# Second attention: queries and keys projected transposed, their halves exchanged by DMA

## The chip, the cores and the metric

The kernel runs on one core of one Trainium2 chip. The metric is the device time of one execution in microseconds, the median of the runs shown. The trace is one execution taken by the hardware profiler on that core.

## What is computed

Six blocks in a row on x of shape (4, 512, 256), each with a layer norm ahead and a residual: a mixture of experts, a latent attention, the mixture again, a gated feed-forward layer with 2:4 sparsity, a second attention, and the feed-forward layer again. The change lies in the second attention alone:

```python
x = (h - mu) * rsqrt(var + EPS) * ln_g + ln_b        # h is already a layer norm of the stream
q = (x @ wq.T + bq).reshape(b, s, 16, 128)           # k and v likewise
q, k = rope(q), rope(k)                              # q*cos + concat(-q[64:], q[:64])*sin
attn = softmax(causal(q @ k.T / sqrt(128)))
return (attn @ v).reshape(b, s, 2048) @ wo.T + bo + residual
```

with 4 batches of 512 tokens, 16 heads of 128 and a model width of 256.

## The kernel before, in words

All engines have their own instruction stream; waits on semaphores are written out by hand, and the order of the work is that of the code. The second attention is the function `mha` (from line 1636). Every value that a matmul reads is kept as a rounded high part and a low part (`_hi`, `_lo`), and `mm3` (line 59, matmuls on lines 61 to 63) makes a product of three matmuls: high by high, high by low, low by high. ACT makes the high part while it empties a bank of PSUM, and DVE or POOL subtracts to get the low part.

**The stage's start.** The weights lie in memory as the model has them. `Turn` (line 118) transposes them on TensorE (line 144), ACT takes the high part (line 150) and DVE the low part (line 161). Parts q and k are loaded during the block before (`Weights.load_ahead`), v and o when a slot comes free. `LayerNorm.dve_stats` and `pool` norm the tokens of all four batches, and `dve_again` and `pool_again` make the scale of the second norm, as h is itself normed.

**One head, step `n`.** `project` (line 1778) makes, for each of four groups of 128 tokens, a bank of 384 columns: tokens on the partitions, and the query, key and value of one head side by side. A fourth kind of matmul (line 1790) adds the biases of query and key from a matrix `chosen` that POOL makes for each head. ACT copies the bank to `raw` (`take`, line 1874) and the values to `v_hi` (line 1879). The rotary embedding is made in this layout, where the two halves of a head lie side by side along the free axis: DVE makes the product with the sine (line 1951), with the halves exchanged by a negative stride, POOL the product with the cosine (line 1930) and the sum (line 1932), four of each; POOL also makes the low part of the values (line 1935). `turn_qk` (line 1793, transposes on line 1797) then transposes queries and keys, eight transposes, and ACT and DVE split them (lines 1884, 1955 and 1958).

**The core of attention** is class `Core` (line 991), unchanged: scores of 512, 384 and 128, and 256 columns in three parts (line 1035 adds the causal mask), row maxima on DVE (line 1041), Exp on ACT (line 1050), normalisation on DVE (lines 1057 and 1061), ten transposes of the attention matrix on TensorE (line 1074), its split on ACT (line 1082) and DVE (line 1088), the product with the values (line 1098), and the output projection (`pe_project`, lines 61 to 63 with split weights for the first twelve heads, line 1165 with unsplit ones for the last four).

**The order.** `all_heads` (line 1170) runs a loop of four heads three times and then four written-out heads with the special cases of a batch's end; around it is a loop over three batches and the last batch. In step `n` TensorE transposes the attention matrix of head `n`, makes the scores of `n + 1`, the value product of `n`, and projects `n + 3`. So work for four heads is under way at a time. At a boundary of two batches DVE norms the next batch (`normal`, line 1960) at the end of step 12, and TensorE transposes it in step 13.

Of the kernel before, what the change touches and what calls it, by code (L numbers as in the profile page):

```python
# [13 lines left out]
F32 = mybir.dt.float32  # L14
F32R = mybir.dt.float32r
# [5 lines left out]
P = 128  # L21
# [142 lines left out]
class LayerNorm:  # L164


    def __init__(self, nc, ctx, name, c):
# [5 lines left out]
        self.apart, self.mean, self.var_eps, self.rstd, self.again = (  # L173
            sb(n, [P, NT]) for n in ("apart", "mean", "var_eps", "rstd", "again"))
# [28 lines left out]

    def dve_again(self, dve):

        dve.wait_ge(self.inv, B)
        dve.tensor_tensor(self.again[:], self.rstd[:], self.rstd[:], ALU.mult).then_inc(self.sum, 1)
        dve.wait_ge(self.sum, NT + 4)
        dve.tensor_tensor(self.again[:], self.again[:], self.apart[:], ALU.mult).then_inc(self.sum, 1)
        dve.wait_ge(self.sum, NT + 5)  # L210
        dve.tensor_scalar(self.again[:], self.again[:], 1.0 / D, LN_EPS, ALU.mult, ALU.add).then_inc(self.sum, 1)

    def pool_again(self, pool):
        pool.wait_ge(self.sum, NT + 6)
        for b in range(B):
            tiles = slice(b * TB, (b + 1) * TB)
            pool.tensor_tensor(self.again[:, tiles], self.again[:, tiles], self.c.minus_half[:, 0:TB], ALU.pow)
# [58 lines left out]
class Turned:  # L276
# [3 lines left out]
    def __init__(self, nc, ctx, name, c, banks, scaled=None):  # L280
        sb = lambda n, s, d=F32: ctx.enter_context(nc.sbuf_tensor(f"{name}_{n}", s, d))
        self.c, self.banks, self.scaled, self.whole = c, banks, scaled, None
        self.xn = sb("xn", [P, TB, D])
        self.xT = [sb("xT_hi", [P, KD, S], F32R), sb("xT_lo", [P, KD, S], F32R)]
# [31 lines left out]
def setup(nc, c, x_in, weights):  # L316

    with ExitStack() as ctx:
        made = nc.alloc_semaphore("constants_made")
        shaped = nc.alloc_semaphore("constants_shaped")  # L320
        causal = ctx.enter_context(nc.sbuf_tensor("causal", [P, 2, P], F32))
        c.x_loaded = [nc.alloc_semaphore(f"x_loaded{b}") for b in range(B)]
        with nc.Block() as block:
# [12 lines left out]
            def _(pool):  # L336
# [3 lines left out]
                pool.memset(c.ones2[:], 1.0).then_inc(made, 1)  # L340
# [8 lines left out]
            def _(dve):  # L349
# [3 lines left out]
                dve.tensor_copy(c.ones2_r[:], c.ones2[:])  # L353
# [1270 lines left out]

def mha_weights(w):

    def place(self):
        self.slot = [self.sb("qk"[i], f"slot{i}", [P, H, D]) for i in range(2)]
        self.o = self.slot[1][:].rearrange("p h d -> p (h d)").rearrange("p (k r) -> p k r", k=KD)
        for i, m in enumerate("qkv"):  # L1630
            self.loads[m] = [(self.slot[i % 2][:], w["w" + m].rearrange("(h p) d -> p h d", p=P))]
# [477 lines left out]
```

## Time and profile before

| | |
|---|---|
| median of 3 runs | 2446.02 us (2437.67 to 2446.62) |
| the profiled execution | 2439.19 us |
| its span | 2437.5 us |
| TensorE busy over the span | 2243.6 us, 92% |
| DVE, ACT, POOL busy | 1752.0 (72%), 1285.2 (53%), 883.4 us (36%) |
| mean granted clock of TensorE | 0.956 |

The busy shares are means over six blocks with different limits. The second attention runs from about 1368 us to 2248 us of the span. A duration in the timeline is that of one instruction, or of several in a row that are merged (x8); instructions of one engine can overlap, above all matmuls, so that the distance of two starts says what one costs in a row.

### The profile page before, as it was taken

To read this page: it belongs to the slowest core of one execution; us is meant where nothing else is said; L and a number is where in the kernel's file an instruction comes from. 1 tells how busy PE (TensorE), PEld (TensorE's weight loads), DVE (VectorE), ACT (ScalarE), POOL (GpSimd) and SP (SyncE) were. 2 spreads that over 40 slices of the span, in tenths; PEclk is the share of its full clock that TensorE was granted. 3 is DMA by queue.
4 is the path that set the end of the run, shared out by engine and by line. 5 is a ranking of instruction groups with operands and counts; after the bars stand their busy time and mean duration, and the time that the engine had idled before them with its cause. 6 is when DMAs were issued, how large, how long until landed. Compare 5 with 4: busy or idle time off the path is not lost. (4 is left out here: it accounts for less than half of the span.)

```text
span 2437.5 us, 42358 instructions
## 1 busy us (share of the span) xinstructions
PE 2243.6 (92%) x14214; PEld 2051.8 (84%) x14214; DVE 1752.0 (72%) x3649; ACT 1285.2 (53%) x2998; POOL 883.4 (36%) x1090
## 2 busy tenths in 40 slices
PE   7999978999999979999889689999999999998796
PEld 6888767989898968888678679989989998997686
DVE  6544546888788877444588768878877887886785
ACT  4333256767676764332344456656655665664452
POOL 3100013323232313000044456656655665664344
PEclk9999888999999988999899889999999999999898
DMA  5000220000000001000200200000000000000001
GB/s 178 1 0 0 58 74 11 0 11 0 11 0 0 0 36 62 1 0 0 70 1 1 79 1 0 0 1 0 0 0 1 0 0 0 1 0 31 22 1 35
DMA packets 28545, 41.95 MB, mean 17 GB/s; under 512 B 10850, under 2 KB 25572, under 8 KB 26084
## 3 DMA queue, kind: packets, MB, share of 16 engines
q1 hardware_dynamic: 28452, 40.78, 5.0%
q8 instruction: 50, 0.82, 0.1%
q14 instruction: 43, 0.35, 0.0%
HBM read 35.01 MB, written 2.10 MB: 15 GB/s over the span
## 5 line engine op out<-in xcount | busy, mean ns | idle before, releaser
L1930 POOL TENSOR_TENSOR mha_raw<-mha_raw,mha_cos 128x256 f32<-128x256 f32 x256 | 202.2, 790 | 102.0 <-DVE mha_part L1951 102.0
L527 ACT ACTIVATE moe_silu<-bank 128x512 f32<-128x512 f32 x112 | 67.2, 600 | 322.2 <-PE bank L63 322.2
L608 DVE TENSOR_TENSOR moe_h<-moe_silu,bank 128x512 f32<-128x512 f32 x112 | 77.0, 688 | 199.2 <-ACT moe_silu L527 198.5
L1874 ACT ACTIVATE mha_raw<-bank 128x384 f32<-128x384 f32 x256 | 123.0, 491 | 161.1 <-PE bank L1790 101.2
L1932 POOL TENSOR_TENSOR mha_raw<-mha_raw,mha_part 128x256 f32<-128x256 f32 x256 | 199.2, 778 | 20.1
L1951 DVE TENSOR_TENSOR mha_part<-mha_raw,mha_sin 128x256 f32<-128x256 f32 x256 | 142.5, 574 | 77.2 <-ACT mha_raw L1874 76.4
L61 PE MATMUL bank<-mha_wqkv_hi,mha_xT_hi 128*128 (+1 forms) x512 | 180.6, 353 | 2.9 <-DVE mha_xT_lo L310 1.6
L1515 POOL TENSOR_TENSOR mla_q_sin<-mla_q,mla_sin 128x128 f32<-128x128 f32 x128 | 56.1, 459 | 349.5 <-ACT mla_q L1443 349.5
L61 PE MATMUL bank<-moe_xT_hi,moe_w_hi 128*128 128x512 f32 x448 | 180.7, 403 | 0.0
L62 PE MATMUL bank<-moe_xT_lo,moe_w_hi 128*128 128x512 f32 x448 | 179.5, 401 | 0.0
L63 PE MATMUL bank<-moe_xT_hi,moe_lo 128*128 128x512 f32 x448 | 178.2, 398 | 0.0
L63 PE MATMUL bank<-mha_wqkv_hi,mha_xT_lo 128*128 (+1 forms) x512 | 173.1, 338 | 0.0
L62 PE MATMUL bank<-mha_wqkv_lo,mha_xT_hi 128*128 (+1 forms) x512 | 173.0, 338 | 0.0
L1061 DVE TENSOR_SCALAR mha_core_p<-mha_core_p,mha_core_inv 128x512 f32<-128x512 f32 (+3 forms) x256 | 162.0, 653 | 6.8
L1050 ACT ACTIVATE mha_core_p<-bank,mha_core_neg_max 128x512 f32<-128x512 f32 (+3 forms) x256 | 134.7, 530 | 58.9 <-DVE mha_core_neg_max L1041 58.9
L1050 ACT ACTIVATE mla_core_p<-bank,mla_core_neg_max 128x512 f32<-128x512 f32 (+3 forms) x256 | 134.3, 527 | 49.6 <-DVE mla_core_neg_max L1041 49.6
L1088 DVE TENSOR_TENSOR mla_core_pT_lo<-bank,mla_core_pT_hi 128x384 fp32r<-128x384 f32 (+1 forms) x192 | 114.9, 599 | 61.0 <-ACT mla_core_pT_hi L1082 60.4
L1935 POOL TENSOR_TENSOR mha_v_lo<-mha_raw,mha_v_hi 128x512 fp32r<-128x512 f32 x64 | 82.5, 1289 | 203.4 <-ACT mha_v_hi L1879 203.4
L879 POOL TENSOR_TENSOR ffn_h_lo<-ffn_h,ffn_h_hi 128x512 fp32r<-128x512 f32 x64 | 102.4, 1630 | 133.9 <-ACT ffn_h_hi L833 133.9
L1082 ACT ACTIVATE mla_core_pT_hi<-bank 128x384 fp32r<-128x384 f32 (+1 forms) x192 | 101.0, 526 | 92.7 <-PE bank L1074 92.5
L61 PE MATMUL bank<-moe_w_hi,moe_h_hi 128*128 128x256 f32 x448 | 129.0, 288 | 5.2 <-DVE moe_h_lo L618 5.2
L1041 DVE TENSOR_REDUCE mla_core_neg_max<-bank 128x1 f32<-128x512 f32 (+3 forms) x256 | 118.5, 484 | 14.9 <-PE bank L1035 8.3
(321 smaller groups left out, 7952.8 us busy)
## 6 DMA issues: line engine op xcount, KB each, us to landing
moe_nat<-in_L_ffn_tiles SPq DMA_DIRECT2D x4, 1536.0 KB, 12.7
moe_nat<-in_L_ffn_tiles SPq DMA_DIRECT2D x4, 1152.0 KB, 9.7
mla_batch<-mla_down SPq DMA_DIRECT2D x4, 640.0 KB, 3.2
x<-in_L_attn_hidden_states SPq DMA_DIRECT2D x4, 512.0 KB, 8.2
mla_nat_o<-in_L_attn_w_o SPq DMA_DIRECT2D x1, 2048.0 KB, 10.4
ffn_nat_g<-in_L_ffn_w_gate SPq DMA_DIRECT2D x2, 1024.0 KB, 7.7
ffn_nat_u<-in_L_ffn_w_up SPq DMA_DIRECT2D x2, 1024.0 KB, 10.0
ffn_nat_d<-in_L_ffn_w_down SPq DMA_DIRECT2D x2, 1024.0 KB, 12.7
```

Of the source, the lines that this page charges most:

```text
L61: pe.matmul(out, w[0], x[0], start=start, stop=False, skip_group_check=True)
L62: pe.matmul(out, w[0], x[1], start=False, stop=False, skip_group_check=True)
L63: return pe.matmul(out, w[1], x[0], start=False, stop=stop, skip_group_check=True)
L879: pool.tensor_tensor(hs[q][1][:, j, :], h[q][:, j, :], hs[q][0][:, j, :].bitcast(F32), ALU.subtract).then_inc(s_lo, 1)
L1041: last = dve.tensor_reduce(self.neg_max[:, i:i + 1], self.score(i), AX_X, ALU.max, negate=True)
L1050: last = act.activation(self.row(i), self.score(i), ACT.Exp, bias=self.neg_max[:, i:i + 1], scale=1.0, accum_out=self.sum[:, i:i + 1])
L1061: last = dve.tensor_scalar(self.row(i), self.row(i), self.inv[:, i:i + 1], None, ALU.mult)
L1088: dve.tensor_tensor(self.pT[1][:, col:col + width], self.turn_bank[part][:, 0:width], self.pT[0][:, col:col + width].bitcast(F32), ALU.sub ...
L1874: act.activation(raw[:, t, :], t_bank[t][:, 0:W3], ACT.Copy).then_inc(s_raw, 1)
L1930: pool.tensor_tensor(mine, mine, cos[:, t, :].unsqueeze(1).broadcast_to([P, 2, DK]), ALU.mult).then_inc(s_cos, 1)
L1932: pool.tensor_tensor(raw[:, t, 0:QK], raw[:, t, 0:QK], part[:, t, :], ALU.add).then_inc(s_qk, 1)
L1951: dve.tensor_tensor(four(part[:, t, :]), four(raw[:, t, 0:QK])[:, :, ::-1, :], table, ALU.mult).then_inc(s_sin, 1)
```

## The change

The host lays the weights out by pairs of heads (`mha_pairs`), already transposed: for each of eight pairs 2048 columns, namely query and key weights of both heads, values of both, output of both. They are loaded pair by pair, five pairs during the block before. No weight is transposed on TensorE. ACT and DVE split each pair in two pieces of 896 columns: pairs 0 and 1 in the run-in, the others one piece per head in the first twelve heads of the first batch. The output weights of odd heads stay unsplit.

Queries and keys are projected transposed: the weights are the stationary side, the tokens the moving one, and a bank of 512 columns has the 128 values of a head on the partitions. ACT adds the bias as it copies the bank to `raw`. The two halves of a head now lie on different partitions; SP exchanges them with two transfers for the keys and two for the queries of each head, in a loop of 64 rounds, into `swapped`. POOL multiplies `swapped` by the sine, DVE `raw` by the cosine once the exchange has landed, and DVE adds. ACT and DVE split from `raw` in SBUF instead of from a bank. The values of a pair are projected together in two jobs of a bank each (two groups of tokens, 256 columns), one job per head; ACT and DVE split them from the bank. The norm is made by a new class `Twice`: batch by batch, with both scales folded into one ACT instruction per tile, and DVE brings the stream itself up to date afterwards (`dve_keep`). The sixteen heads of a batch are written out (`mha_heads`), with a loop over the two middle batches.

```diff
 def mha_weights(w):
-        for i, m in enumerate("qkv"):
-            self.loads[m] = [(self.slot[i % 2][:], w["w" + m].rearrange("(h p) d -> p h d", p=P))]
+        for p in range(PAIRS):
+            self.loads[str(p)] = [(self.nat[:, PAIRS - 1 - p, :], w["pairs"][:, p * PAIR:(p + 1) * PAIR])]
...
             @block.sync
             def _(sp):
+                for p in range(PAIRS):
+                    weights.load(sp, str(p))
+                with sp.Fori(0, B * H) as n:
+                    for i in range(2):
+                        sp.wait_ge(s_raw, n * 2 + i + 1)
+                        for (a0, a1), (b0, b1) in (HALVES, HALVES[::-1]):
+                            sp.dma_start(swapped[a0:a1, i, :], raw[b0:b1, i, :]).then_inc(s_swapped[i], 16)
...
             @block.tensor
-                        for k in range(KD):
-                            mm3(pe, t_bank[t][:, 0:W3], x.k(k, slice(t * P, (t + 1) * P)),
-                                [y[:, k, bass.ds(h * W3, W3)] for y in wqkv], k == 0, False)
-                        pe.matmul(t_bank[t][:, 0:QK], chosen[:], bqk[:], start=False, stop=True,
-                                  skip_group_check=True).then_inc(s_proj, 1)
-                def turn_qk(n):
+                def project(p, u, i):
+                    for k in range(KD):
+                        last = mm3(pe, qk_bank[i][:], [of_pair(y, p, first + k * P, P) for y in (w_hi, w_lo)], x.k(k), k == 0, k == KD - 1)
+                def project_values(p, i):
+                    for t in range(2):
+                        for k in range(KD):
+                            last = mm3(pe, v_bank[:, t * D:(t + 1) * D], x.k(k, slice((2 * i + t) * P, (2 * i + t + 1) * P)),
+                                       [of_pair(y, p, V_AT + k * D, D) for y in (w_hi, w_lo)], t == 0 and k == 0, k == KD - 1)
...
                 def step(n, b, head, pair, u, tail, first, last):
+                    if left > 2:
+                        pe.wait_ge(s_raw, n * 2 + 5)
                     core.pe_turn(pe, n, 0)
...
+                    pe.wait_ge(s_v_lo, n + 2 + (1 if tail == H - 3 else 0) - (1 if left == 1 else 0))
                     core.pe_turn(pe, n, 2)
...
                     core.pe_values(pe, n, u)
+                        project(pair(3), u + 3, 0)
                     if left > 1:
                         core.pe_scores(pe, n + 1, 2)
+                    if left > 3:
+                        project(pair(3), u + 3, 1)
+                    project_out()
+                    next_values()
...
             @block.scalar
+                def take_raw(n, head, earlier=True):
+                        act.wait_ge(s_proj, n * 2 + i + 1)
+                        if earlier:
+                            act.wait_ge(s_qk_lo, n * 2 + i - 1)
+                        act.activation(raw[:, i, :], qk_bank[i][:], ACT.Identity, bias=bias_of[i][:, head:head + 1], scale=1.0).then_inc(s_raw, 1)
...
             @block.gpsimd
-                        pool.tensor_tensor(mine, mine, cos[:, t, :].unsqueeze(1).broadcast_to([P, 2, DK]), ALU.mult).then_inc(s_cos, 1)
-                        pool.tensor_tensor(raw[:, t, 0:QK], raw[:, t, 0:QK], part[:, t, :], ALU.add).then_inc(s_qk, 1)
+                def turn(n):
+                    for i in range(2):
+                        pool.wait_ge(s_swapped[i], n * 32 + 32)
+                        pool.tensor_tensor(swapped[:, i, :], swapped[:, i, :], sin[:], ALU.mult).then_inc(s_sin, 1)
...
             @block.vector
-                        dve.tensor_tensor(four(part[:, t, :]), four(raw[:, t, 0:QK])[:, :, ::-1, :], table, ALU.mult).then_inc(s_sin, 1)
+                def turn_by(n, i):
+                    dve.wait_ge(s_raw, n * 2 + i + 1)
+                    dve.wait_ge(s_swapped[i], n * 32 + 32)
+                    dve.tensor_tensor(raw[:, i, :], raw[:, i, :], cos[:], ALU.mult).then_inc(s_cos, 1)
+                def turned(n):
+                        dve.tensor_tensor(raw[:, i, :], raw[:, i, :], swapped[:, i, :], ALU.add).then_inc(s_rot, 1)
...
                     core.dve_pT(dve, n, 0)
                     core.dve_pT(dve, n, 1)
+                    if left > 2:
+                        turn_by(n + 2, 0)
                     if left > 1:
                         core.dve_max(dve, n + 1, 0)
                     core.dve_pT(dve, n, 2)
+                    if left > 2:
+                        turn_by(n + 2, 1)
+                    if first and tail is None:
+                        split(n + 4, pair(4), u % 2)
                     if left > 1:
                         core.dve_max(dve, n + 1, 1)
                         core.dve_norm(dve, n + 1, 0)
+                    if left > 2:
+                        turned(n + 2)
                     if left > 1:
                         core.dve_max(dve, n + 1, 2)
-                    if tail is None:
+                    if u % 2 == 0:
...
                     if left > 2:
                         low_qk(n + 2)
...
+                        low_values(n + 2, (u // 2 + 1) % 2, u % 2)
```

## Rows read from the trace of the kernel before

**Rows 1.** The page: the span.

```profile
span 2437.5 us, 42358 instructions
```

**Rows 2.** Windows: stretch and length, busy us of PE, PEld, DVE, ACT, POOL, then clock, DMA.

```profile
1700.00:1750.00 50.00, 50.00 (x352) 48.85 (x352) 42.02 (x91) 31.71 (x80) 31.83 (x41) 1.00 0.00 0
```

**Rows 3.** Timeline of TensorE in one head: start, us, engine, line, out and in.

```profile
1700.01 1.06 PE L1797 MATMUL bank<-ident,mha_raw 128*128 128x128 f32 x8
...
1700.82 0.42 PE L61 MATMUL bank<-mha_wqkv_hi,mha_xT_hi 128*128 x1
...
1701.78 0.34 PE L63 MATMUL bank<-mha_wqkv_hi,mha_xT_lo 128*128 x1
...
1701.95 0.28 PE L1790 MATMUL bank<-mha_bqk,mha_chosen 128*128 128x256 f32 x1
...
1702.07 0.27 PE L61 MATMUL bank<-mha_wo_hi,mha_core_oT_hi 128*128 x1
...
1710.74 0.40 PE L1098 MATMUL bank<-mha_core_pT_lo,mha_v_hi 128*128 128x512 f32 x1
...
1710.97 0.39 PE L1098 MATMUL bank<-mha_core_pT_hi,mha_v_lo 128*128 128x512 f32 x1
...
1712.21 1.09 PE L1797 MATMUL bank<-ident,mha_raw 128*128 128x128 f32 x8
```

**Rows 4.** Timeline of TensorE: output projection with unsplit weights.

```profile
1624.85 1.89 PE L1165 MATMUL bank<-mha_wo_last,mha_core_oT_whole 128*128 128x256 f32 x8
```

**Rows 5.** DVE by line and shape: count, busy us, mean ns; 1690 to 1790, then first attention.

```profile
L1951 DVE TENSOR_TENSOR mha_part<-mha_raw,mha_sin 128x256 f32<-128x256 f32 x32 | 17.6, 570 | 9.4 <-ACT mha_raw L1874 9.4
L1061 DVE TENSOR_SCALAR mha_core_p<-mha_core_p,mha_core_inv 128x384 f32<-128x384 f32 x9 | 9.9, 1101 | 0.3
...
L1061 DVE TENSOR_SCALAR mha_core_p<-mha_core_p,mha_core_inv 128x512 f32<-128x512 f32 x8 | 7.9, 987 | 0.3
...
L1061 DVE TENSOR_SCALAR mla_core_p<-mla_core_p,mla_core_inv 128x512 f32<-128x512 f32 x6 | 2.9, 487 | 0.2
```

**Rows 6.** The value split's mean on POOL; then DVE and POOL at the same time.

```profile
L1935 POOL TENSOR_TENSOR mha_v_lo<-mha_raw,mha_v_hi 128x512 fp32r<-128x512 f32 x64 | 82.5, 1289 | 203.4 <-ACT mha_v_hi L1879 203.4
...
1706.55 0.43 DVE L1951 TENSOR_TENSOR mha_part<-mha_raw,mha_sin 128x256 f32<-128x256 f32 x1 [0.67 <-ACT mha_raw L1874]
1706.56 1.01 POOL L1932 TENSOR_TENSOR mha_raw<-mha_raw,mha_part 128x256 f32<-128x256 f32 x1
...
1707.54 0.73 POOL L1930 TENSOR_TENSOR mha_raw<-mha_raw,mha_cos 128x256 f32<-128x256 f32 x1
...
1707.72 0.83 DVE L1951 TENSOR_TENSOR mha_part<-mha_raw,mha_sin 128x256 f32<-128x256 f32 x1 [0.74 <-ACT mha_raw L1874]
```

**Rows 7.** Instructions of 512 columns with SBUF inputs: DVE (timeline), ACT (by line).

```profile
1406.77 0.69 DVE L310 TENSOR_TENSOR mha_xT_lo<-mha_part,mha_xT_hi 128x512 fp32r<-128x512 f32 x1 [2.68 <-ACT mha_xT_hi L304]
...
L1879 ACT ACTIVATE mha_v_hi<-mha_raw 128x512 fp32r<-128x512 f32 x9 | 5.9, 653 | 0.0
```

**Rows 8.** A transfer from SBUF to SBUF: issue to landing (page), and the issue itself.

```profile
mla_batch<-mla_down SPq DMA_DIRECT2D x4, 640.0 KB, 3.2
...
373.12 0.52 SPq L1332 DMA_DIRECT2D mla_batch<-mla_down  x1
```

**Rows 9.** Timelines: the stage's start, and the like norm of an earlier block.

```profile
1368.42 5.35 PE L144 MATMUL bank<-ident,mha_nat_slot 128*128 128x128 f32 x24 [4.07 <-PEq L2049]
...
1404.14 1.97 PE L290 MATMUL bank<-ident,mha_xn 128*128 128x128 f32 x8 [5.04 <-DVE mha_xn L1968]
...
1408.84 0.69 PE L61 MATMUL bank<-mha_wqkv_hi,mha_xT_hi 128*128 128x384 f32 x1 [1.58 <-DVE mha_xT_lo L310]
...
1440.32 0.22 PE L1098 MATMUL bank<-mha_core_pT_hi,mha_v_hi 128*128 128x128 f32 x1
...
907.90 1.34 DVE L244 BATCH_NORM_STATS2 moe_ln_stats<-x 128x6 f32<-128x256 f32 x4
...
912.08 2.07 ACT L273 ACTIVATE moe_xn<-x,moe_ln_shift,moe_ln_rstd 128x256 f32<-128x256 f32 x4 [3.07 <-POOL moe_ln_shift L266]
```

**Rows 10.** Waits from 1440 to 2200: total us, times, longest.

```profile
PE bank L1098 <- DVE mha_core_pT_lo L1088: 16.1, 5, 4.8
```

More of the change, by code:

```diff
@@ L1636, in mha, with mha_heads, batch @@
+def mha_heads(eng, step):
+    def batch(b, first, last):
+        for h in range(H):
+            step(b * H + h, b, lambda k, h=h: (h + k) % H, lambda k, h=h: (h + k) // 2 % PAIRS, h % AHEAD,
+                 h if h >= H - AHEAD else None, first, last)
+    batch(0, True, False)
+    with eng.Fori(1, B - 1) as b:
+        batch(b, False, False)
+    batch(B - 1, False, True)
 def mha(nc, c, name, a, weights, following):
     w = {k[len("L1_attn_"):]: v for k, v in a.items() if k.startswith("L1_attn_")}
-    W3 = 3 * DK
@@ new lines, in _, with step @@
+                pe.wait_ge(s_v_lo, 1)
+                project_values(0, 1)
+                for i in range(2):
+                    pe.wait_ge(s_raw, i + 1)
+                    project(0, 1, i)
+                pe.wait_ge(s_qk_lo, 2)
+                for part in range(3):
+                    core.pe_scores(pe, 0, part)
+                pe.wait_ge(s_w_lo, 4)
+                for i in range(2):
+                    pe.wait_ge(s_raw, 2 + i + 1)
+                    project(1, 2, i)
+                def step(n, b, head, pair, u, tail, first, last):
@@ L1862, in step @@
                         core.pe_clear(pe, bo[:])
[L1864 removed]
+                mha_heads(pe, step)
             @block.scalar
             def _(act):
[L1868 to L1874 removed]
@@ new lines, in normal @@
+                def normal(b, rows):
+                    ln.act_normal(act, b, lambda t: xn[:, t, :], rows)
+                weights.wait(act, "0")
+                for i in range(2):
+                    split(0, i)
+                normal(0, lambda t: c.x[:, t, :])
+                act.wait_ge(s_small, 16 * SMALL)
+                x.act(act, 0)
+                take_raw(0, 0, False)
+                for i in range(2):
+                    take_values(i, 0, i)
+                weights.wait(act, "1")
@@ L1894, in _, with step @@
+                for i in range(2):
+                    split(1, i)
+                take_qk(0)
+                take_raw(1, 1)
+                for part in range(3):
+                    core.act_exp(act, 0, part)
+                for p in range(2, PAIRS):
+                    weights.wait(act, str(p))
                 take_qk(1)
-                take(2)
-                def step(n, b, h, pair, u, tail, last):
+                take_raw(2, 2)
+                def step(n, b, head, pair, u, tail, first, last):
@@ L1980, in _, with step @@
+                turned(1)
                 low_qk(1)
-                rope(2)
-                def step(n, b, h, pair, u, tail, last):
+                for b in range(1, B):
+                    ln.dve_again(dve, b)
+                def step(n, b, head, pair, u, tail, first, last):
                     left = H - tail if last and tail is not None else H
```

471 lines of the change are left out of this document (219 added, 252 removed).

## The prediction

> **What bounds the kernel now.** I read the table of windows first, because the share over the whole span mixes six stages. The span is 2437.5 us [rows 1] and the profiled execution 2439.2 us; the runs shown have a median of 2446.0 us, 0.3% more, and one of them is at 2437.7, so the sum below is made against 2439.2. In a window inside the second attention TensorE is busy for 50.00 of 50 us at full granted clock, DVE for 42.02, ACT for 31.71 and POOL for 31.83 [rows 2]. Then the timeline of one head on TensorE: its eight transposes of the rotated queries and keys start at 1700.01 and those of the next head at 1712.21, so a head takes 12.20 us, with nothing idle in it [rows 3]. There are 64 heads in this stage (16 in each of 4 batches), some 780 us. TensorE sets the pace there; every other engine has slack. So two questions decide: how much TensorE work leaves a head, and which engine is next when it has left.
>
> **TensorE per head.** Three things change. The eight transposes go: 1700.01 to 1700.82 is 0.81 us [rows 3]. The four bias matmuls L1790 go (ACT adds the bias as it empties the bank): 0.12 us each from start to start, 0.47 in all [rows 3]. The projection was 24 matmuls of 384 columns at 0.17 us, 4.2 us; it becomes 12 of 512 columns (0.23 us, as the two L1098 rows show) and 12 of 256 columns (0.12 us, as the bias matmul shows), 2.76 + 1.42 = 4.2 us [rows 3]. That is equal: the columns are the same. 12.20 - 0.81 - 0.47 = 10.92 us. One thing is added: odd heads now use the unsplit output weights, as only the last four of sixteen did. That costs four matmuls in eight passes, 1.89 us with an overlap of some 0.17 at the end [rows 4], against 12 x 0.12 = 1.42: +0.3 us on half of the heads instead of a quarter. The mean goes from 12.27 to 11.07 us, and TensorE alone would give 1.2 x 64 = 77 us.
>
> **DVE per head.** It is at 42.02/50 of 12.20, that is 10.25 us [rows 2]. Out go four rotary products of 0.57, 2.28 us [rows 5], and 0.15 for the output split of which a head in four is spared. Also out go the times that the normalisation now waits behind POOL: the 512-column scaling takes 0.99 us here and 0.49 in the first attention, the 384-column one 1.10 here and can't need more than 0.49 alone, together 1.1 us [rows 5]. POOL's split of the values (1.29 us [rows 6]) and its rotary work at that point of the head disappear. In come two cosine products, two sums and the low half of the values, five instructions on 128x512. The nearest row, with both inputs in SBUF, is 0.69 us [rows 7]; instructions in a row overlap a little, so I take 0.65, 3.25 in all. 10.25 - 2.28 - 0.15 - 1.1 + 3.25 = 10.0 us.
> The Trainium skill (VectorE: DVE Perf Modes, the section on the TRN2 errata) has a table by which an SBUF operation costs 58 cycles plus its columns at 0.96 GHz; that makes an estimate of 0.59 us each, a head shorter by 0.3 us and a total lower by 19 us. The row stays the price here.
>
> **What DVE waits for.** First, the last row maximum must be followed by an Exp and then by the copy of the rotated keys on ACT before DVE can form their low half: two ACT instructions of at most 0.65 us [rows 7], 1.3 us, in which DVE does the output split (0.69) on even heads only: 0.95 us on average. Second, the sine product on POOL. The trace shows that POOL and DVE exclude each other when DVE has two SBUF inputs: a 256-column product that DVE starts 0.18 us after a POOL product takes 0.83 us, to just behind that one's end; and a POOL sum started 0.01 us after a DVE product takes 1.01 us in place of 0.7, so whoever starts first goes first [rows 6]. The two sine products have the shape of the values' split, 1.29 us each [rows 6]. When do they run? ACT empties a key bank when the low keys are formed; SP then issues two transfers of 64 partitions. A transfer between SBUF places of 640 KB landed 3.2 us after issue, and one issue holds SP for 0.52 us [rows 8]. These are 128 KB. The bounds are 0.5 and 3.2; I take 2.0, nearer to the row of the same kind. So the keys land 0.5 + 2.0 + some 0.2 = 2.7 us after they are taken. DVE in this time does the low queries, two normalisations, the low values and two splits of the attention matrix, 3.3 us of its work, and then comes to the cosine product. POOL is thus 0.6 us into the sine product and DVE waits for the remaining 0.65 us. The second product mostly clears. 10.0 + 0.95 + 0.65 = 11.6, of which some 0.1 overlaps; **I take 11.5 us a head**, more than TensorE's 11.07: DVE is the next bound, with bounds of 11.07 and 12.9 (POOL first in full, both times). 64 x (12.27 - 11.5) = **-49 us**.
>
> **The start of the stage.** All weight transposes go (the host lays the weights out). Before, the stage opened at 1368.42 and the first projection came at 1408.84 [rows 9]. After, only batch 0 has to be normed. The like chain elsewhere, from statistics to four normed tiles, is 907.90 to 914.15, 6.25 us; the second norm adds at most the part behind the statistics, 912.08 - 907.90 - 1.34 = 2.84; from transposes to projection it is 1404.14 to 1408.84, 4.70 [rows 9]. 1368.42 + 13.8 = 1382.2, 26.6 us earlier. The weight splits of pair 0 lie beside it. Then the run-in: from first projection to first value product took 31.5 us [rows 9]. Now the statistics of three more batches (1.34 us each for the reading [rows 9], and six small instructions) stand on DVE ahead of the first maxima, and each head's keys make the trip by DMA, while POOL's eight rotary operations are gone: between 0 and +8, I take +4. **-23 us**.
>
> **The first batch** splits one piece of 896 columns per head, for 12 heads, on ACT and DVE: 0.69 x 896/512 = 1.2 us on DVE at most [rows 7]. With DVE as the bound it shows, 12 x 1.0 = **+12 us** (0 if TensorE still covers it).
>
> **The three batch boundaries** now stall TensorE for up to 4.8 us on DVE's splits, because the norm of the next batch stands ahead of them [rows 10]. ACT takes half of it; but two value jobs follow each other through one bank there. From -14 to +14; I take 0.
>
> The loads of three more weight pairs pass on SP ahead of the first swaps and are over by the time of the run-in; if not, the first swap is some us later, once. 64 trips of the SP loop at four issues of 0.52 are 2.1 us of 11.5: no bound. **Sum:** -49 - 23 + 12 + 0 = -60: 2439.2 - 60 = 2379 us.
>
> **Rivals.** (a) TensorE stays the bound: DVE's waits overlap so well that a head takes 11.07 us. For it: DVE's work without waits is 10.0. Against: a 0.65 wait at a fixed place in every head. 2439 - 77 - 23 + 4 = 2343 us. (b) POOL goes first more often, DVE waits a full 1.29 for one product and half of one for the other, 12.1 us a head: 2439 - 11 - 11 = 2417 us. For it: DVE and POOL are released by the same landing. Against: in the row with nearly equal starts, DVE was in front. (c) Slower: the swaps are late. Up to a landing of 2.6 us DVE does not wait for them; beyond, it waits at the cosine product with the maxima, and through them Exp and scores, queued behind it. Then it no longer meets POOL, so a head is 10.85 plus the wait, and the change loses its whole gain when that is 12.4, at a landing of 4.2 us. At 5 us a head is 13.25: +63 - 11 = +52, 2491 us. Against: five times the bytes landed in 3.2 [rows 8]; for it: four dependent transfers per head on one queue, which no row shows.
>
> **How the numbers follow.** Forecast 0.50, (a) 0.18, (b) 0.20, (c) 0.12. The likeliest gives 2379. Its own range, with splits from 0 to +14, boundaries +-14 and run-in +-4, is 2355 to 2403. With (a) and most of (b) the range is 2335 to 2432; what is left out is (c), the far end of (b) and boundaries that go well together with (a). About 0.5% (12 us) is what a measurement of this kernel can tell from no change. Faster by more than that: the forecast, (a) and six tenths of (b), 0.80; within it the rest of (b) and little of (c), 0.10; slower 0.10.
>
> **What would show it.** In the timeline of a middle head, TensorE should show some 0.4 us of idle time ahead of the transposes of the attention matrix, released by DVE's normalisation; a head of 11.5 us; DVE busy for 45 of 50 us in a window; cosine products at a mean of some 1.0 us against 0.69, sums at 0.69; swaps landing in about 2 us; the first projection near 1382; heads of the first batch longer by 1 us. Wrong, if DVE idles on the swap's queue, if TensorE is busy for 50 of 50, or if the cosine product is never held.

## The result and the profile after

The changed kernel takes 2437.8 us (median of 20 runs, 2429.4 to 2444.3), the kernel before 2444.5 us (20 runs, 2437.7 to 2449.7): a ratio of 0.9973 with a 95% interval of 0.9963 to 0.9983. It is 0.3% faster, where 2.5% was forecast, and the time lies outside the range of 2335 to 2432. The profiled execution took 2437.9 us; its span, from the page:

```profile
span 2436.2 us, 38614 instructions
```

The sum of the prediction was made against the profiled execution of before, 2439.2 us, whose span is 2437.5 [rows 1]; so the pieces of the two spans can be laid side by side. "Value product" is the first matmul that multiplies the attention matrix of a head with its values.

| stretch | before | after | difference | forecast |
|---|---|---|---|---|
| start of the program to the opening of the second attention | 1368.4 | 1380.1 | +11.7 | 0 |
| opening to first projection | 40.4 | 13.7 | -26.7 | -26.6 |
| first projection to first value product | 31.5 | 42.1 | +10.6 | +4 |
| first to last value product: | 801.1 | 804.1 | +3.0 | -36.5 |
| - heads 1 to 12 of batch 1, mean | 12.20 | 13.02 | +9.8 in all | +2.8 |
| - heads 1 to 12 of batches 2 to 4, mean | 12.22 | 11.95 | -9.6 in all | -27.7 |
| - four heads at each of three batch ends, sum | 184.1 | 182.0 | -2.1 | -9.2 |
| - last three intervals, sum | 30.7 | 35.4 | +4.7 | -2.3 |

The start, from DVE's timeline, beside [rows 9]:

```profile
1380.06 1.40 DVE L228 BATCH_NORM_STATS2 mha_ln_stats<-x 128x6 f32<-128x256 f32 x4 [12.08 <-PEq L2099]
...
1413.92 1.40 DVE L228 BATCH_NORM_STATS2 mha_ln_stats<-x 128x6 f32<-128x256 f32 x4
...
1422.30 1.34 DVE L1026 TENSOR_REDUCE mha_core_neg_max<-bank 128x1 f32<-128x512 f32 x3
```

and from TensorE's:

```profile
1393.73 0.80 PE L61 MATMUL bank<-mha_xT_hi,mha_w_hi 128*128 128x512 f32 x1 [1.65 <-DVE mha_xT_lo L294]
...
1435.79 0.22 PE L1083 MATMUL bank<-mha_core_pT_hi,mha_v_hi 128*128 128x128 f32 x1
```

The first projection stands 13.7 us behind the opening, as worked out. Then the statistics of the three other batches run from 1413.92 to 1422.30, directly ahead of the first maxima. TensorE also ran this run-in at a lower granted clock than before. From first projection to first value product, in the table of windows, before and then after:

```profile
1408.84:1440.30 31.46, 24.51 (x136) 23.38 (x137) 15.60 (x31) 14.23 (x30) 19.82 (x27) 0.90 0.00 1
1393.73:1435.80 42.07, 26.47 (x97) 21.93 (x98) 28.58 (x79) 14.63 (x27) 12.82 (x17) 0.72 0.16 38
```

A middle stretch, in the table of windows, beside [rows 2]:

```profile
1700.00:1750.00 50.00, 48.23 (x294) 41.45 (x293) 43.00 (x97) 30.84 (x72) 12.61 (x9) 1.00 0.19 43
```

No engine is full any more. TensorE has 48.23 of 50 us, DVE 43.00, and yet most heads take 11.8 to 12.2 us. The waits from 1690 to 1790 (total, times, longest) say what they wait for:

```profile
DVE mha_kT_lo L1972 <- ACT mha_kT_hi L1871: 7.7, 9, 1.2
...
DVE mha_v_lo L1979 <- ACT mha_v_hi L1875: 6.3, 8, 0.8
ACT mha_v_hi L1875 <- PE bank L63: 4.9, 8, 0.7
...
PE bank L1083 <- DVE mha_core_pT_lo L1073: 3.1, 8, 0.7
```

Read from below: once a head TensorE waits for DVE (the low part of the attention matrix), ScalarE (ACT in the lines) waits for TensorE (the projection of the values), DVE waits for ScalarE (their high part). In DVE's queue the low part of the attention matrix stands behind the low part of the values, so the chain comes back to its start: that is a closed ring. DVE's other wait, for the keys' high part, was forecast. One head in DVE's timeline:

```profile
1912.76 0.69 DVE L1972 SCALAR_TENSOR_TENSOR mha_kT_lo<-mha_raw,mha_kT_hi 128x512 fp32r<-128x512 f32 x1 [0.49 <-ACT mha_kT_hi L1871]
1913.37 0.68 DVE L1975 TENSOR_TENSOR mha_qT_lo<-mha_raw,mha_qT_hi 128x512 fp32r<-128x512 f32 x1
1913.97 0.22 DVE L1042 RECIPROCAL mha_core_inv<-mha_core_sum 128x1 f32<-128x1 f32 x2
...
1916.08 0.69 DVE L1979 TENSOR_TENSOR mha_v_lo<-bank,mha_v_hi 128x512 fp32r<-128x512 f32 x1 [0.79 <-ACT mha_v_hi L1875]
1916.69 1.14 DVE L1073 TENSOR_TENSOR mha_core_pT_lo<-bank,mha_core_pT_hi 128x384 fp32r<-128x384 f32 x2
1917.75 1.19 DVE L1962 TENSOR_TENSOR mha_raw<-mha_raw,mha_cos 128x512 f32<-128x512 f32 x1
1918.86 0.68 DVE L1026 TENSOR_REDUCE mha_core_neg_max<-bank 128x1 f32<-128x512 f32 x1
1919.46 0.54 DVE L1073 TENSOR_TENSOR mha_core_pT_lo<-bank,mha_core_pT_hi 128x384 fp32r<-128x384 f32 x1
1919.93 0.70 DVE L1962 TENSOR_TENSOR mha_raw<-mha_raw,mha_cos 128x512 f32<-128x512 f32 x1
...
1921.80 1.29 DVE L1968 TENSOR_TENSOR mha_raw<-mha_raw,mha_swapped 128x512 f32<-128x512 f32 x2
...
1924.58 0.69 DVE L1972 SCALAR_TENSOR_TENSOR mha_kT_lo<-mha_raw,mha_kT_hi 128x512 fp32r<-128x512 f32 x1 [1.15 <-ACT mha_kT_hi L1871]
...
1927.94 0.69 DVE L1979 TENSOR_TENSOR mha_v_lo<-bank,mha_v_hi 128x512 fp32r<-128x512 f32 x1 [0.82 <-ACT mha_v_hi L1875]
```

and the other two links of the ring, from TensorE's and ScalarE's timelines:

```profile
1920.06 0.45 PE L1083 MATMUL bank<-mha_core_pT_hi,mha_v_hi 128*128 128x384 f32 x1 [0.32 <-DVE mha_core_pT_lo L1073]
...
1926.99 0.28 PE L63 MATMUL bank<-mha_w_hi,mha_xT_lo 128*128 128x256 f32 x1
...
1927.31 0.60 ACT L1875 ACTIVATE mha_v_hi<-bank 128x512 fp32r<-128x512 f32 x1 [0.65 <-PE bank L63]
```

Once around, the ring is 3.98 us on DVE's side (1916.08 to 1920.06), 7.25 on TensorE's (to 1927.31) and 0.63 on ScalarE's (to 1927.94): 11.86 us, the whole head, with no slack in it. The wait for the keys' high part, at 1924.58, lies beside the ring.

POOL's timeline of the same head has its two sine products:

```profile
1917.11 2.98 POOL L1935 TENSOR_TENSOR mha_swapped<-mha_swapped,mha_sin 128x512 f32<-128x512 f32 x2 [8.84 <-DMA mha_swapped<-mha_raw]
```

POOL starts at 1917.11, DVE's cosine product of the keys at 1917.75; it takes 1.19 us in place of 0.69, and the maximum and the last low part stand behind it, so these 0.5 us are on the ring. The whole stage, DVE by line and shape from 1440 to 2200 (count, busy, mean ns, idle before):

```profile
L1962 DVE TENSOR_TENSOR mha_raw<-mha_raw,mha_cos 128x512 f32<-128x512 f32 x118 | 119.4, 1011 | 0.8 <-DMA mha_swapped<-mha_raw 0.8
L1968 DVE TENSOR_TENSOR mha_raw<-mha_raw,mha_swapped 128x512 f32<-128x512 f32 x120 | 78.3, 694 | 0.0
...
L1972 DVE SCALAR_TENSOR_TENSOR mha_kT_lo<-mha_raw,mha_kT_hi 128x512 fp32r<-128x512 f32 x60 | 41.5, 692 | 49.3 <-ACT mha_kT_hi L1871 49.3
...
L1979 DVE TENSOR_TENSOR mha_v_lo<-bank,mha_v_hi 128x512 fp32r<-128x512 f32 x59 | 40.8, 691 | 48.6 <-ACT mha_v_hi L1875 48.5
```

The swaps on the page (count, size, median us from issue to landing):

```profile
mha_swapped<-mha_raw SPq DMA_DIRECT2D x256, 128.0 KB, 2.2
```

The swaps land in 2.2 us and DVE hardly ever waits for them. The cosine products take 1011 ns on the mean, as forecast. What was not forecast is the last row by line: 0.8 us a head ahead of the values' low part.

### The profile page after: what moved, and what is told of

It reads as the page before. It is cut to its first block and busy times, and to the rows that moved or that the text cites. A ratio compares the mean times of both kernels' runs of the same rounds, so it can differ in the third digit from the quotient of the medians.

```text
span 2436.2 us, 38614 instructions
## 1 busy us (share of the span) xinstructions
PE 2186.0 (90%) x13254; PEld 1919.4 (79%) x13254; DVE 1757.4 (72%) x3687; ACT 1267.9 (52%) x2870; POOL 566.6 (23%) x581
## 5 line engine op out<-in xcount | busy, mean ns | idle before, releaser
L1935 POOL TENSOR_TENSOR mha_swapped<-mha_swapped,mha_sin 128x512 f32<-128x512 f32 x128 | 183.6, 1439 | 630.4 <-DMA mha_swapped<-mha_raw 629.5
L1962 DVE TENSOR_TENSOR mha_raw<-mha_raw,mha_cos 128x512 f32<-128x512 f32 x128 | 128.7, 1006 | 7.6 <-DMA mha_swapped<-mha_raw 7.5
L62 PE MATMUL bank<-moe_lo,moe_h_hi 128*128 128x256 f32 x448 | 127.1, 284 | 0.0
L63 PE MATMUL bank<-moe_w_hi,moe_h_lo 128*128 128x256 f32 x448 | 126.7, 283 | 0.0
L1026 DVE TENSOR_REDUCE mha_core_neg_max<-bank 128x1 f32<-128x512 f32 (+3 forms) x256 | 117.7, 480 | 4.4 <-PE bank L1020 4.4
L1067 ACT ACTIVATE mha_core_pT_hi<-bank 128x384 fp32r<-128x384 f32 (+1 forms) x192 | 94.5, 527 | 50.0 <-PE bank L1059 49.5
L1073 DVE TENSOR_TENSOR mha_core_pT_lo<-bank,mha_core_pT_hi 128x384 fp32r<-128x384 f32 (+1 forms) x192 | 109.1, 592 | 13.6 <-ACT mha_core_pT_hi L1067 12.9
L61 PE MATMUL bank<-mha_xT_hi,mha_w_hi 128*128 128x512 f32 x256 | 107.4, 420 | 9.0 <-DVE mha_lo L1955 5.0
L1083 PE MATMUL bank<-mha_core_pT_hi,mha_v_hi 128*128 128x128 f32 (+3 forms) x256 | 89.8, 351 | 26.8 <-DVE mha_core_pT_lo L1073 26.8
```

Of the source, the lines that this page charges most:

```text
L61: pe.matmul(out, w[0], x[0], start=start, stop=False, skip_group_check=True)
L62: pe.matmul(out, w[0], x[1], start=False, stop=False, skip_group_check=True)
L63: return pe.matmul(out, w[1], x[0], start=False, stop=stop, skip_group_check=True)
L1026: last = dve.tensor_reduce(self.neg_max[:, i:i + 1], self.score(i), AX_X, ALU.max, negate=True)
L1067: act.activation(self.pT[0][:, col:col + width], self.turn_bank[part][:, 0:width], ACT.Copy).then_inc(self.pT_act, 1)
L1073: dve.tensor_tensor(self.pT[1][:, col:col + width], self.turn_bank[part][:, 0:width], self.pT[0][:, col:col + width].bitcast(F32), ALU.sub ...
```

## The experiments

Below the changed kernel, each row is that kernel with the edit shown further down; the edits are written short, without prefixes, conditions and arguments. Those with an interval below ran four to ten times, the others once. Once-run kernels are compared by the stretches of their trace, which repeat: 801.1 and 800.1 us for the 63 intervals of the kernel before, 804.1 and 804.2 for the changed one. The table gives one profiled execution of each: opening of the second attention; first projection to first value product; first to last value product; mean head of batches 2 and 3 (heads 1 to 12); the execution's time.

| kernel | opens | run-in | 63 intervals | head | us |
|---|---|---|---|---|---|
| before | 1368.4 | 31.5 | 801.1 | 12.23 | 2439.2 |
| before, again | 1378.6 | 30.7 | 800.1 | 12.24 | 2446.4 |
| changed | 1380.1 | 42.1 | 804.1 | 11.94 | 2437.9 |
| changed, again | 1383.0 | 42.0 | 804.2 | 11.91 | 2440.9 |
| cos_late | 1381.4 | 42.0 | 811.3 | 12.04 | 2446.1 |
| v_late | 1376.6 | 41.9 | 836.2 | 12.72 | 2465.3 |
| cos_v_late | 1379.9 | 42.0 | 838.3 | 12.64 | 2471.9 |
| sin_narrow | 1380.5 | 38.0 | 765.2 | 11.36 | 2394.3 |
| sin_behind | 1376.4 | 42.0 | 795.1 | 11.77 | 2424.3 |
| sin_dve | 1379.8 | 41.9 | 855.8 | 12.58 | 2488.8 |
| splits_first | 1373.4 | 52.0 | 788.9 | 11.95 | 2424.9 |
| stats_early | 1380.7 | 36.8 | 800.7 | 11.89 | 2428.8 |
| qk_first2 | 1376.7 | 42.1 | 773.5 | 11.60 | 2404.0 |
| qk_first2_stats | 1380.7 | 37.0 | 775.0 | 11.71 | 2404.6 |
| qk_stats_behind | 1372.8 | 37.0 | 778.1 | 11.60 | 2399.3 |
| oT_alone | 1379.0 | 42.1 | 822.5 | 12.27 | 2454.3 |
| qk_oT | 1373.2 | 41.8 | 774.2 | 11.58 | 2400.6 |
| oT_first | 1380.9 | 36.9 | 748.8 | 11.18 | 2377.7 |

**1. The order in DVE's queue.** The first theory was that one instruction's place, the cosine product ahead of the maximum, closes the ring.

```diff
 dve_pT(n, 1)
-turn_by(n + 2, 0)
 dve_max(n + 1, 0)
 dve_pT(n, 2)
+turn_by(n + 2, 0)
 turn_by(n + 2, 1)
```

> One edit to the changed kernel: on DVE the cosine product of the keys (head n+2) stands behind the third probability low part of head n instead of ahead of the next head's first maximum. Ring theory (DVE's order closes a ring: third low part, value product, values' projection, values' low part, next head's low parts, cosine product, maximum, third low part): a steady head falls from 11.82 us to the 11.4 us that TensorE is busy in one (48.2 of 50 us), so about 45 heads x 0.4 = 18 us less, some 2420 us. Rival (DVE's sum of work and waits sets the head, wherever the product stands): 11.8 us, 2438 us. Rival (TensorE is bound after all and its busy time is its floor already): 11.7 us or more.

```diff
 dve_pT(n, 1)
+low_values(n + 1)          # in head n, ahead of the keys' cosine product
...
-low_values(n + 2)          # at the end of head n
```

> One edit to the changed kernel: the values' low part on DVE moves from the end of a head to behind the next head's second probability low part, so that DVE does not wait 0.8 us for ScalarE's high part ahead of the probabilities. Ring theory: the 0.8 us of wait leaves the ring, the 0.7 us of work stays in it; the head falls by 0.3 to 0.42 us to 11.4 to 11.5 us. Rival (DVE's sum sets the head): the wait was slack of DVE, so it falls by up to the 0.8 us as well, unless TensorE stops it; together with cos_late the two are told apart. Rival (TensorE waits only for the maximum's chain): 11.8 us.

> Both edits of cos_late and v_late. Ring theory: 11.4 us a head if TensorE's busy time of 11.4 us is its floor, as much as either edit alone and no more; if that busy time holds stalls that the records show as work, 11.0 to 11.2 us. Total 2415 to 2422 us. Rival (DVE's sum): cos_late 11.8, v_late and this one alike.

All three missed. cos_late is level with the kernel before (0.9999, 0.9981 to 1.0016), cos_v_late slower (1.0111, 1.0075 to 1.0147). In cos_late both cosine products now meet POOL's; DVE by line, 1690 to 1790:

```profile
L1962 DVE TENSOR_TENSOR mha_raw<-mha_raw,mha_cos 128x512 f32<-128x512 f32 x17 | 20.1, 1219 | 0.0
```

And the values' low part frees the bank into which TensorE turns the third piece of the attention matrix; put later, it stops TensorE in every head. Waits of v_late, 1690 to 1790:

```profile
PE bank L1059 <- DVE mha_v_lo L1979: 10.9, 8, 1.4
...
DVE mha_core_pT_lo L1073 <- ACT mha_core_pT_hi L1067: 10.6, 8, 1.5
```

**2. POOL's part.** Its product cut to 4 columns (the other 508 are left without the sine), put behind DVE's, and taken over by DVE:

```diff
-tensor_tensor(swapped[:, i, :], swapped[:, i, :], sin[:])
+tensor_tensor(swapped[:, i, 0:4], swapped[:, i, 0:4], sin[:, 0:4])
```

> POOL's sine product is cut from 512 columns to 4 of each tile, so 508 columns are not multiplied by the sine; everything else of the changed kernel stays. It prices what POOL's product costs DVE (the cosine product took 1006 ns on the mean against 690 ns for the like DVE subtraction). If POOL's hold of DVE is in the ring: the keys' cosine product falls from 1.16 to 0.69 us and the head from 11.82 to about 11.4 us. If it is beside the path: 11.8 us. The cosine products fall to 0.69 us in either case.

```diff
 pool.wait_ge(s_swapped[i], n * 32 + 32)
+pool.wait_ge(s_cos, n * 2 + i + 1)
```

> The ring theory as first put fell: with the cosine product behind the third low part the head stayed at 11.7 to 12.2 us, and with POOL's product cut it was 11.31 us with TensorE busy 50.00 of 50 us. New theory (hold): POOL's sine product starts with the same swap landing as DVE's cosine product and holds it back (1.16 us for 0.68), and these 0.5 us stand in DVE's queue ahead of the maximum and the third low part. One edit to the changed kernel: in the steady loop POOL's sine product of a tile waits for DVE's cosine product of the same tile; all work stays. Hold theory: the cosine products of the steady heads fall to 0.69 us, the sine products to 1.3 us, the head to 11.3 to 11.45 us, the total by some 45 heads x 0.45 = 20 us to about 2418 us. Rival (latency: sin_narrow was faster since the sums had their operand 2.6 us earlier): the sums come later still, the head stays at 11.8 us or above. Rival (the product holds whatever DVE has next from SBUF): the hold moves to the queries' cosine product and the normalisation, 11.6 to 11.8 us.

```diff
-pool: turn(n) for n from 2
 turned(n):
+    dve.tensor_tensor(swapped[:, i, :], swapped[:, i, :], sin[:])
     dve.tensor_tensor(raw[:, i, :], raw[:, i, :], swapped[:, i, :])
```

> From head 2 on both sine products run on DVE, directly ahead of each sum, and POOL does nothing in the head; all work stays. DVE gets 2 x 0.68 us and loses the 0.5 us of hold. It idled about 1.3 to 1.6 us in a head of 11.82 us (0.8 ahead of the values' low part, 0.5 or 1.15 ahead of the keys' low part). Hold theory: DVE's head becomes its own sum, 9.55 us busy of the run without POOL's product plus 1.37 = 10.9 us and what it must wait; 11.4 to 12.2 us, total 2415 to 2455 us. Rival (POOL's share of the work was needed, DVE is bound): 12.5 us or more.

sin_narrow, a window and then DVE by line (1690 to 1790):

```profile
1700.00:1750.00 50.00, 49.65 (x316) 43.75 (x314) 41.68 (x101) 32.20 (x74) 2.29 (x9) 1.00 0.22 51
```

```profile
L1962 DVE TENSOR_TENSOR mha_raw<-mha_raw,mha_cos 128x512 f32<-128x512 f32 x16 | 10.9, 682 | 0.4 <-DMA mha_swapped<-mha_raw 0.4
```

Without the hold (682 ns in place of 1011) the head is 11.36 us and TensorE all but full. But sin_behind, which keeps all work, gives 11.77; its ratio is 0.9940 (0.9919 to 0.9962). Its DVE timeline, and TensorE's waits from 1690 to 1790:

```profile
1918.20 0.68 DVE L1964 TENSOR_TENSOR mha_raw<-mha_raw,mha_cos 128x512 f32<-128x512 f32 x1
...
1919.86 0.93 DVE L1964 TENSOR_TENSOR mha_raw<-mha_raw,mha_cos 128x512 f32<-128x512 f32 x1
...
1921.57 0.89 DVE L1046 TENSOR_SCALAR mha_core_p<-mha_core_p,mha_core_inv 128x512 f32<-128x512 f32 x1
```

```profile
PE bank L61 <- DVE mha_core_oT_lo L1128: 2.1, 4, 0.5
```

The keys' product is free (0.68), but POOL, whose two products now start at 1918.96 and 1920.88, holds the queries' product (0.93) and the 512-column scaling (0.89 for 0.49): the rival with the moving hold. TensorE's wait has moved too, to the low part of the attention output. sin_dve ends at its rival: 12.58 us a head and 2488.8 us. DVE's two more products cost 1.37 us and the hold that is gone gives back 0.66, which leaves 0.71; the head is 0.64 us longer. POOL's share of the work is needed, and DVE's time counts almost in full in this order.

**3. First batch and start.** splits_first moves 12 splits on ScalarE and 12 on DVE ahead of the head loop; stats_early:

```diff
+dve_stats(1)
 x.dve(0)
 keep(0)
+dve_stats(2), dve_stats(3)
 turn_by(0, 0), turn_by(0, 1)
...
-dve_stats(1), dve_stats(2), dve_stats(3)
 dve_max(0, 0)
```

> All weight splits of pairs 2 to 7 (12 on ScalarE, 12 on DVE) stand ahead of the head loop instead of one in each of the first batch's first 12 heads. If the splits are what makes the first batch slower: its heads fall from 13.0 us to the 11.8 us of the other batches (12 x 1.2 = -14 us), and the run-in from the first projection to the first value product grows by 12 x about 1.05 = +13 us; total within 5 us of the changed kernel. Rival (the first batch is slow for another reason, as the clock after the start): heads stay at 13 us and the total rises by some 13 us.

> The layer norm statistics of batches 1 to 3 on DVE (6.4 us in front of the first maximum) move into DVE's two waits of the start: one batch ahead of the low part of the transposed rows (4.0 us idle there), two behind the kept rows (5.4 us idle there). If they are on the path: from the first projection to the first value product 42.1 us fall to 36 us, and the stage by as much. Rival (the scores or ScalarE's table load end the wait anyway): 40 us or more.

In splits_first the first twelve heads take 12.04 us in place of 13.02 (-11.8 us in all) and the run-in grows by 9.9: the splits are what the first batch pays. In stats_early the run-in falls by 5.3 us. Timeline of TensorE in stats_early:

```profile
1394.35 0.80 PE L61 MATMUL bank<-mha_xT_hi,mha_w_hi 128*128 128x512 f32 x1 [1.65 <-DVE mha_xT_lo L294]
...
1431.19 0.31 PE L1083 MATMUL bank<-mha_core_pT_hi,mha_v_hi 128*128 128x128 f32 x1
```

**4. The 11.7 us ahead of the stage.**

> The changed kernel once more, unchanged, for the time at which the second attention opens (1380.0 us in its first profile, 1368.4 in that of before). Six further profiles of kernels that differ from it only inside that stage had 1373.4 to 1381.4. Theory (the 11.6 us ahead of the stage are the scatter of the batch boundaries of the first attention, which no edit touches): between 1373 and 1382 again, with the same head times as in its first profile.

> The kernel before once more, unchanged. If the 11.6 us are scatter: its second attention opens anywhere from 1368 to 1382 us, and boundaries of the first attention take 11.4 or 13.5 us as in the changed kernel. Rival (the changed kernel's loads ahead or its layout delay the stages in front): within 3 us of 1368 again.

The changed kernel opened the stage at 1383.0, just above the expected 1373 to 1382. The kernel before, once more: its third stage on DVE, and its second attention,

```profile
916.94 1.34 DVE L244 BATCH_NORM_STATS2 moe_ln_stats<-x 128x6 f32<-128x256 f32 x4
...
1378.56 5.32 DVE L179 BATCH_NORM_STATS2 mha_ln_stats<-x 128x6 f32<-128x256 f32 x16 [11.87 <-PEq L2049]
```

9 us of scatter are there when the first attention ends (907.90 in [rows 9]), in two profiles of one kernel. Between 300 and 600 us, inside the first attention, TensorE's granted clock was 0.93 in the first of them and 0.90 in the second (0.91 and 0.90 in the two of the changed kernel); which of the two, clock or waits, came first was not tried. Two profiles of before give 1368.4 and 1378.6, fourteen with the edits and two of the changed kernel 1372.8 to 1383.0: most of the 11.7 is scatter. A remainder of some microseconds can't be excluded from two profiles of before.

**5. Breaking the ring at ScalarE.**

```diff
 act_exp(n + 1, 1)
-act_exp(n + 1, 2)
+act.wait_ge(scored, n * 3 + 6)
 take_qk(n + 2)
+act_exp(n + 1, 2)
```

> So far: a head's time is DVE's own work plus its two waits on ScalarE. Changed kernel 10.17 us busy + 0.8 ahead of the values' low part + 0.8 ahead of the keys' low part = 11.8; sin_dve about 11.0 + 1.45 = 12.5, measured 12.5; sin_narrow 9.55 and TensorE full at 11.31. Theory (DVE's ring with its waits): one edit to the changed kernel, ScalarE takes the rotated keys and queries ahead of the last Exp instead of behind it (and waits for the last scores of the head, which still read the old keys), so that DVE finds the keys' high part ready: its wait of 0.5 to 1.15 us ahead of the keys' low part falls to 0 to 0.3, the head to 11.31 us with TensorE busy 50 of 50 us, the first batch's heads from 13.0 to 12.3; total 45 x 0.5 + 12 x 0.7 = some 30 us less, about 2408 us. Rival (POOL's hold of DVE alone decides, as the run without POOL's product suggested): 11.8 us, 2438 us. Rival (the last Exp comes later and the normalisation waits for it in the wait's place): 11.7 us or more, with a DVE wait on ScalarE at the last normalisation.

> qk_first2 and stats_early together. If they add: 5 to 8 us less than qk_first2, about 2401 us, faster than the kernel before by some 1.8%. If the start is hidden by something else: as qk_first2.

qk_first2: 2406.2 us, 0.9844 (0.9822 to 0.9867); with the statistics early 2400.7 us, 0.9823 (0.9801 to 0.9846). The totals came out; the way did not quite. The mean head fell by 0.34 us, not 0.5, and the first batch's by 0.30, not 0.7; batch ends (-8.5 us) and the last heads (-4.3) gave the rest. Waits of qk_first2, 1690 to 1790:

```profile
DVE mha_v_lo L1981 <- ACT mha_v_hi L1875: 13.8, 9, 2.0
PE bank L1083 <- DVE mha_core_pT_lo L1073: 1.6, 4, 0.5
```

The wait for the keys is gone and the one for the values has grown by as much (6.3 to 13.8), since the first lay beside the ring. What fell is DVE's side of the ring: POOL's hold got shorter, the cosine products of the stage have a mean of 873 ns in place of 1011. DVE now has time to spare, but in one place. Alternate heads still take 11.6 to 11.95 us.

**6. The other links.** sin_behind's edit on top, then the output's low part ahead of the sums:

> qk_first2_stats with sin_behind's edit: in the steady loop POOL's sine product of a tile waits for DVE's cosine product of the same tile. Theory (the heads of 11.6 to 11.95 us are the hold of the keys' cosine product, 1.3 us in place of 0.68 with the third low part queued behind it): now that DVE has 2 us to spare in a head elsewhere, the moved hold of some 0.7 us falls there, all steady heads take 11.31 to 11.4 us and the total is 45 x 0.3 = 13 us less, about 2388 us. Rival (these heads wait for the values' high part, whatever POOL does): 11.6 to 11.95 us in every other head again, about 2400 us. Rival (the moved hold meets the normalisation that TensorE waits for): 11.7 us in all heads, 2405 to 2415 us.

```diff
 dve_norm(n + 1, 0)
+dve_oT(n)
 turned(n + 2)
 dve_max(n + 1, 2)
-dve_oT(n)
```

> qk_stats_behind with one more edit: on DVE the low part of the attention output (even heads only) stands ahead of the two rotary sums instead of behind them and the last maximum. Theory (a place in DVE's queue, 1.7 us of sums and maximum ahead of what TensorE waits for): TensorE's waits for it vanish (10.2 us in 15 heads there), the even heads fall from 11.95 to 11.35 us, the total by some 28 heads x 0.6 = 15 us, to about 2388 us. Rival (the sums, 0.7 us later, make the next wait: the keys' low part or the last normalisation, which hold the transposes): 11.6 to 11.95 us again, about 2400 us.

> The changed kernel with one edit: on DVE the low part of the attention output stands ahead of the two rotary sums. Ring theory (several links, each of which must be shortened): in the changed kernel TensorE waits ahead of the value product for the probabilities' third low part, not for this instruction, and DVE's work and its waits on ScalarE stay; the head stays at 11.7 to 11.9 us, total about 2435 us. Rival (this place was the one that cost, in all the runs): 11.2 to 11.4 us, about 2405 us.

> qk_first2 and the output's low part ahead of the sums, without sin_behind and without stats_early. If POOL's hold of the keys' cosine product ahead of the maximum still costs: alternate heads keep 11.6 us or more, mean 11.4 to 11.6, total 2395 to 2400 us. If DVE's spare time now covers the hold: 11.2 us as in oT_first, total 2380 to 2385 us, the 5 us of the start being all that differs.

qk_stats_behind missed and came out at its first rival: 2403.6 us (0.9848, 0.9828 to 0.9868), with 11.35 and 11.95 us in turn. TensorE's waits, 1640 to 2040:

```profile
PE bank L61 <- DVE mha_core_oT_lo L1128: 10.2, 15, 1.2
```

This instruction stands behind the sums and the last maximum in DVE's queue. With it moved, oT_first takes **2376.1 us**, 0.9720 of the kernel before (0.9701 to 0.9739), faster than both. Its window:

```profile
1700.00:1750.00 50.00, 50.00 (x314) 44.46 (x314) 45.61 (x101) 32.33 (x77) 12.67 (x10) 1.00 0.19 43
```

TensorE is full, at 11.18 us a head. It went beyond its expectation (2388): the even heads gained 0.87 us instead of 0.6, and the heads of the first batch (0.46 on the mean) and the batch ends (5.8 us in all) gained as well. The last two runs show that this edit did not do it alone. With ScalarE's order but without POOL behind DVE the head is 11.58 us. The output's low part alone makes it 12.27, worse than unchanged, where 11.7 to 11.9 was expected: the sums come later, and TensorE waits for the normalisation as well. Waits of oT_alone, 1690 to 1790:

```profile
PE bank L1059 <- DVE mha_core_p L1046: 5.2, 7, 1.6
PE bank L1083 <- DVE mha_core_pT_lo L1073: 3.0, 6, 0.6
```

The edits do not add. ScalarE's order alone takes 31 of the 55 us (63 intervals: 804.1 to 773.5). On top of it neither POOL behind DVE (775.0 to 778.1, statistics early) nor the output's low part (773.5 to 774.2) gains anything; with both, 748.8 is reached.

## Why the prediction missed

The bounds that the prediction names for its own sum (splits 0 to +14, batch ends 14 either way, run-in 4) make 2349 to 2399, not 2355 to 2403; the measured time lies outside either.

- **Opening to first projection, and the swaps: right.** -26.7 us for -26.6; landing 2.2 us for 2.0. Rival (c), late swaps, fell.
- **TensorE per head: right in size.** 11.07 us was the estimate, 11.18 the measured full engine in oT_first.
- **What DVE waits for: the step that failed.** DVE's hold by POOL was priced at 0.65 us and measured 2 x (1.011 - 0.682) = 0.66; the wait for the keys 0.95, measured 7.7 / 9 = 0.86. DVE's own work was 10.0; measured 43.00 / 50 x 11.9 = 10.2 with the hold in it, 9.6 without. That sums to 11.1, less than forecast. What is missing is a third wait, 6.3 / 8 = 0.8 us ahead of the values' low part: 11.9. The projection of the values is the last thing TensorE does in a head, ahead of the next transposes; so DVE waits for TensorE there, by way of ScalarE, and TensorE for DVE 4 us later. TensorE's idle time was looked for ahead of the transposes of the attention matrix, released by the normalisation; it stands ahead of the value product, 3.1 / 8 = 0.4 us, released by the low part. The step added DVE's waits as if DVE alone set the pace, and took TensorE's 11.07 as a bound that leaves slack. Neither engine was the bound; the ring of 11.86 us was. From first to last value product that leaves 40 of the 59 us by which the span misses the forecast: 18 in heads 1 to 12 of batches 2 to 4, 7 in the first twelve heads, the rest at the batch ends and in the last heads.
- **Rival (a), TensorE stays the bound,** did not come about in the changed kernel's order. Three edits of order bring it about, which shows that the work itself allowed it. None of the prediction's signs of being wrong came about either: they looked for late swaps, a full TensorE or no hold, and not for a ring. Rival (b)'s price, 12.1 us a head, lies nearest, but not by its mechanism: POOL held no more than forecast.
- **The Trainium skill** (VectorE: DVE Perf Modes, the section on the TRN2 errata) gave an estimate of 0.59 us for an SBUF operation of 512 columns; the record shows 0.69, but the next instruction starts 0.60 us behind it (1913.37 to 1913.97). The trace agrees with the page in the distance that counts, and 0.65 was too much.
- **Start, mis-sized:** +4 was forecast, within 0 to +8, and +10.6 measured. The statistics were named, with 3 x 1.34 us for the reading; with their small instructions they took 8.4 us (1413.92 to 1422.30), and stats_early shows 5.3 us of that on the path. In sin_narrow, without POOL's sine products, the run-in is 38.0, 4.1 us less. The granted clock of 0.72 for 0.90 had no term in the sum: TensorE had waited 13.0 us for the normed tiles, where before it had transposed weights, and the projections of 512 columns came 0.42 us apart at first (1394.75 to 1395.17) and 0.23 later. What the clock, the second value job behind DVE and the swaps cost was not separated.
- **First batch: right.** +12 forecast for the splits; 13.02 - 12.04 = 0.98 a head, 11.8 us.
- **Ahead of the stage:** the sum took one execution of before that ran fast there; its repeat opened the stage 10 us later. That this is scatter rests on two profiles of before.

## What to carry to other kernels

When an edit takes work off the engine that was the bound, list for each engine's queue every wait on another engine and follow whether the chain returns to its start; a ring of small waits holds a kernel whose engines are all below full. Add up the ring once around: if it makes the whole step, a wait beside it can go without gain. Such a ring is not broken by moving the first instruction that one sees: made alone, one of the three edits that filled TensorE lengthened the heads by 18 us (804.1 to 822.5), and together they shortened them by 55 (to 748.8). Before a term is made of a few microseconds, look at a second profile of the same kernel.

## What the runs showed of the hardware

POOL's product holds DVE's products of two SBUF operands (0.68 to 1.2 us) and the 512-column scaling (0.49 to 0.89), but not the maxima or the low parts that read a PSUM bank: 0.68 and 0.54 us beside POOL in the head above. Over the stage (1440 to 2200) the 512-column maxima have a mean of 679 ns and the 384-column low parts 546, against 684 and 548 in sin_narrow, where POOL is all but idle. The Trainium skill (SBUF — State Buffer, the section "SBUF: two separate sides") calls the port pair of the two engines an exclusive lock that the first to start keeps for its whole instruction, against DVE operations in a two-port mode or with two SBUF inputs. By that rule the maxima and low parts, which have one SBUF operand or none, go on beside POOL; the rows above agree. The scaling, with one SBUF operand, was held too; by the rule that takes a two-port mode, which no row here shows.
